# Eight identity matmuls in TensorE's pause of a graph-attention edge phase

**Profiler page.** One profiled execution on the slowest core, in us unless ns is written; L12 is line 12 of the kernel. 1 busy time (PEld: TensorE's weight loads), 2 busy tenths in 40 slices (PEclk: granted clock), 3 DMA queues, 4 the chain that ended last, 5 costly groups with the idle time before them and its releaser, 6 DMA issues.

```text
span 2738.9 us, 44245 instructions
## 1 busy us (share of the span) xinstructions
PE 1710.1 (62%) x9388; PEld 1241.5 (45%) x9389; DVE 1866.9 (68%) x7817; ACT 1093.6 (40%) x3476; POOL 1615.5 (59%) x1586
## 2 busy tenths in 40 slices
PE   3466666666666613208887507878878777874191
PEld 2255455554544412105555405556565555664061
DVE  8888887887877786792222427778877778786351
ACT  3143444444433311121212007777776777771020
POOL 0455565655555588887777766656556566620425
PEclk7788887888887856656778657889898989895596
DMA  4223332333347640001000133323333335842253
GB/s 115 80 72 81 84 85 74 85 80 79 79 81 75 66 109 2 2 2 3 3 2 2 3 86 96 89 77 95 84 86 82 84 89 82 84 42 62 74 166 117
DMA packets 164195, 189.03 MB, mean 69 GB/s; under 512 B 89142, under 2 KB 130592, under 8 KB 163961
## 3 DMA queue, kind: packets, MB, share of 16 engines
q0 software_dynamic: 66816, 141.22, 26.0%
q1 hardware_dynamic: 83702, 31.43, 4.8%
q10 hardware_dynamic: 13444, 13.93, 1.6%
HBM read 156.49 MB, written 28.88 MB: 68 GB/s over the span
## 4 chain that ended last, share of the span: by engine, by line
DVE 29%; PE 28%; issue 22%; POOL 8%; DMA 7%; DVEq 4%; ACT 1%; SPq 0%; POOLq 0%; ACTq 0%
POOL work L614 6%; PE bank L756 6%; PE bank L792 5%; DVE work L1685 5%; PE bank L937 4%; DMA work<-table_gnn,work 3%; PE bank L900 2%; DVE acc_all L1695 2%; DVE bank L1542 2%; PE bank L970 1%; DMA work<-edges_by_dst 1%; PE bank L1027 1%; DMA x_rows<-in_x_dram 1%; PE bank L1019 1%; PE bank L827 1%
## 5 line engine op out<-in xcount | busy, mean ns | idle before, releaser
L614 POOL DMA_INDIRECT work<-table_gnn,work x496 | 493.8, 996 | 448.4 <-PE bank L792 212.6
L599 POOL DMA_INDIRECT edges_by_src<-stage_pay,stage_pos x400 | 534.3, 1336 | 121.9 <-issue 115.8
L1685 DVE TENSOR_REDUCE work<-bank 125x4 f32<-125x512 f32 x496 | 305.1, 680 | 119.8 <-PE bank L840 119.6
L792 PE MATMUL bank<-work 128*125 128x257 f32 x992 | 301.3, 470 | 99.6 <-DVE work L1621 99.6
L1093 ACT ACTIVATE work<-bank 128x1 f32<-128x1 f32 (+5 forms) x675 | 160.8, 280 | 441.6 <-PE bank L884 149.1
L775 PE MATMUL bank<-acc_all,work 125*128 x992 | 222.3, 323 | 159.1 <-DVE work L1542 151.4
L792 PEld LDWEIGHTS bank<-work 128*125 128x125 f32 x992 | 229.7, 238 | 169.0 <-DVE work L1621 122.4
L638 POOL DMA_INDIRECT rows<-table_gnn,work x176 | 176.4, 1002 | 135.1 <-PE bank L756 67.7
L1542 DVE CUSTOM_DVE_ANT_0 bank<-work,bank 128x256 f32<-128x256 f32 x496 | 209.5, 423 | 48.2 <-DMA work<-table_gnn,work 40.4
L836 PE MATMUL bank<-work,ident_n 125*125 125x512 bf16 x496 | 205.4, 414 | 36.8 <-DVE work L1685 36.8
L638 POOL DMA_INDIRECT tmp_all<-table_gnn,work x160 | 160.5, 1003 | 95.1 <-issue 50.4
(11 more groups left out here) (488 smaller groups left out, 4048.6 us busy)
## 6 DMA issues: line engine op xcount, KB each, us to landing
work<-table_gnn,work POOLq DMA_INDIRECT x656
x_by_expert<-work ACTq DMA_DIRECT2D x1, 7168.0 KB, 27.0
tmp_all<-x_by_expert SPq DMA_DIRECT2D x14, 512.0 KB, 4.9
y_by_expert<-work SPq DMA_DIRECT2D x14, 512.0 KB, 3.2
edges_by_src<-stage_pay,stage_pos POOLq DMA_INDIRECT x400, 2.6
table_gnn<-rows ACTq DMA_DIRECT2D x1, 3295.9 KB
table_gnn<-rows ACTq DMA_DIRECT2D x1, 3137.2 KB
x_rows<-in_x_dram SPq DMA_DIRECT2D x1, 3125.0 KB
```

What stands on the lines that cost most here:

```text
L599: pool.indirect_dma_start(out=buckets[which], out_offset=bass.IndirectOffsetOnAxis(ap=stage_pos[par][:, c:c + 1], axis=0), in_=stage_pay[p ...
L614: pool.indirect_dma_start(out=far0[slot][:, j, 0:S0], out_offset=None, in_=table0, in_offset=bass.IndirectOffsetOnAxis(ap=ebuf0[slot].bitc ...
L792: mm = pe.matmul(bank[6 + k][0:BN, 0:S0], hot_w[:, j, :], far0[slot][:, j, 0:S0], start=(jj == 0), stop=(jj == SUB - 1))
L1685: dve.tensor_reduce(tile_max[slot % 2][:, j, :], bank[(slot * T1 + j) % 3][0:BN, :].rearrange("p (h e) -> p h e", h=H), AX.X, ALU.max).the ...
```

**Starting point.**

| What | Value |
| --- | --- |
| median of 3 executions | 2736.81 us (2734.01 to 2742.2) |
| the profiled execution's own time | 2740.64 us |
| its span | 2738.9 us |
| TensorE busy over the span | 1710.1 us, 62% |
| VectorE busy | 1866.9 us, 68% |
| ScalarE busy | 1093.6 us, 40% |
| GpSimd busy | 1615.5 us, 59% |
| mean granted TensorE clock over the span | 0.783 of full |
| TensorE, VectorE, ScalarE, GpSimd busy from 1800 to 1900 us | 81.02, 76.32, 73.75, 60.12 us |
| granted TensorE clock from 1800 to 1900 us | 0.89 |

**Computes.**

```python
alpha = alpha_src[row] + alpha_dst[col]
alpha = jax.nn.leaky_relu(alpha, negative_slope=0.2)
alpha_max = jax.ops.segment_max(alpha, row, num_segments=num_nodes)
alpha = jnp.exp(alpha - alpha_max[row])
alpha_sum = jax.ops.segment_sum(alpha, row, num_segments=num_nodes)
alpha = alpha / jnp.clip(alpha_sum[row], 1e-16)
messages = alpha[:, :, None] * x_h[col]
out = jax.ops.segment_sum(messages, row, num_segments=num_nodes)
```

**Patch.** A function `keep_busy` is added and called in each step of the second edge phase, between the second item of `sums1` and `own_scores`. It waits until VectorE has read all score banks of step `n`, and then issues eight bf16 matmuls, identity against the identity repeated four times (512 columns), into bank 0. Nothing reads their result; the next writer of bank 0 starts it anew.

```diff
+BUSY = 8
...
+            def keep_busy(n):
+
+                pe.wait_ge(S["max_read"], n * T1 + T1 + 3)
+                for _ in range(BUSY):
+                    pe.matmul(bank[0][:, :].rearrange("p (a n) -> p a n", a=4), ident_b[:, :],
+                              ident_b[:, :].unsqueeze(1).to_broadcast([128, 4, 128]), start=True, stop=True)
+
...
                 if had:
                     sums1(n - 1, before, 1)
+                keep_busy(n)
                 own_scores(n, slot)
                 if left >= 2:
                     turn_ad(n + 1, after, u + 1, 1 - par)
```

**After the run.** Run time went down by 1.5%.

| | Before | After |
| --- | --- | --- |
| median | 2736.41 us (2734.01 to 2742.2, 4 runs) | 2697.35 us (2689.74 to 2703.83, 4 runs) |
| span of the profiled execution | 2738.9 us | 2696.2 us |
| TensorE busy | 1710.1 us | 1718.1 us |
| mean granted clock of the span | 0.783 | 0.802 |

The ratio after to before is 0.9848, with a 95% interval of 0.9829 to 0.9867: 1.5% faster. The same stretches of the two traces put the gain in the second edge phase. From the own scores of the second step to those of the 29th the kernel before takes 718.0 us (start 1689.26 to 2407.28) and the changed one 671.2 us (1691.16 to 2362.39), 46.8 us less. What lies ahead of and behind this stretch came out 4.1 us longer together, though apart from the first and the last steps of the phase nothing was changed there (the phase itself began anywhere from 1636 to 1644 us in the five profiled kernels of this study).

The account below looks back on a forecast made before the run. The ring between VectorE and TensorE in the second edge phase was taken as the path: 1.9 us a step over 30 steps, 57 us, less 7 us, gives 50 us, or 2687 us, range 2668 to 2722 us.

Parts of the forecast that it names:

- the pause to be what lowers the granted clock: TensorE, ahead of the own scores in the second edge phase: idling 2.9 us a step lowers the clock to 0.50.
- the eight end inside the pause and add nothing to the path: Pause ahead of own scores: eight matmuls take 1.8 us at full clock, leave about 1.2 us idle, and delay nothing.
- VectorE does not swallow the gain: VectorE's wait for the first new scores, 3.9 us a step, exceeds the 1.9 us won, so the gain comes through.
- The gain of a cured step: Second edge phase: 1.4 us from the first sum plus perhaps 0.5 us around it, 1.9 us a step.
- The allowance for steps that are not cured: Second edge phase: 7 us off 57 us for steps where the clock still falls or another engine ends last.
- The other side: Clock falls nonetheless: eight at 1.2 GHz delay own scores in 30 steps, 18 us, to 2755 us; slower chance 0.04.

**Why the prediction was right, and where its terms were off.**

**The main cause.** In each step TensorE pauses until VectorE has the running maxima, and then computes the own scores of the edges, turns a table, makes two sums of messages and builds the new scores, for which VectorE waits. The forecast took the pause to be what lowers the granted clock. That held: eight matmuls in it whose result nobody reads keep the clock at 1.00 (2.4 GHz) through the two sums and the turns in most steps, and this way from own to new scores lies on the ring between the two engines that sets each step. Before, the clock fell to 0.50 (1.2 GHz) in 26 places between 1700 and 2400 us, for 153.6 us; with the eight it fell in 10, for 44.3 us. That is 109.3 us less at half speed; half of it, 54.7 us, is an estimate of what matmuls would save had TensorE been busy in all of it. Measured were 46.8 us from the second of the 31 steps of this edge phase to the 29th, and 1.5% of the kernel (ratio 0.9848, 0.9829 to 0.9867).

**That it is the work and not the instructions** is shown by the same eight matmuls, at the same place and behind the same wait, with 16 columns instead of 512: 2740.69 us against 2741.12 us of the kernel before, ratio 1.0005 (0.999 to 1.002). With four of 512 columns the ratio was 0.9931 and with twelve 0.9808.

**The step "the eight end inside the pause and add nothing to the path" held.** They took 1.89 us (1.8 us forecast), and 1.47 us of the pause stayed idle (1.2 us forecast), where 3.2 us had been. VectorE still ended last before the own scores in every step but one, at the turn of the unrolled loop, where they began 0.24 us behind its last operation and not the usual 0.06 us.

**The step "VectorE does not swallow the gain" held.** Its wait for the first new scores fell from 3.9 to 2.1 us a step, so that it still waited: the time from own scores to new scores fell by 48.5 us over the 27 steps from the second to the 28th, and the stretch that holds them by 46.8 us.

**The gain of a cured step was under-sized.** The forecast was 1.9 us: 1.4 us for the first sum and 0.5 us for what lies around it. The way from own scores to first new scores took 8.2 us on average before (222.1 over 27) and about 5.8 us in a step whose clock stayed up, 2.4 us less. The 1.4 us of the one sum that was taken from the rows was a low case: in many steps that sum took 3.83 us, not 3.40 us, the next one up to 2.75 us instead of 2.02 us, and the small matmuls between the sums gained too (0.68 us for four of them before, 0.44 us after).

**The allowance for steps that are not cured was too small.** The forecast took 7 us off for them. Had all 27 steps run at about 5.85 us, 64 us would have come (222.1 less 158); 47 us came, so 17 us were missing. Of the 27, 21 were at full clock on this way and 6 were not. Some of those followed pauses with the same 1.47 us idle as in cured steps; two stood by a late gather, for which VectorE waited 3.2 us in the longest case, and TensorE 3.8 us; VectorE's two waits are 4.0 us together. So 57 less 7 us was forecast for 30 steps and 64 less 17 us came over 27: the mechanism was right, but that the sum comes out near is in part luck, since the two errors nearly cancel. Forecast were 50 us for the kernel; measured were 39 us between the medians and 42.7 us between the profiled spans.

**The other side did not come.** It supposed that the clock falls already while the eight run, so that they take 3.5 us and delay the own scores, to 2755 us. In the changed kernel one of them took 377 to 380 ns from start to end in every step of the phase, the duration at full clock. They start right behind a sum, with the clock at 1.00, and every fall behind this pause between 1700 and 2400 us began after the own scores had started.

**Where the rest lies.** With twelve matmuls, which leave 0.60 us idle in most steps, the falls behind the pause were gone from 1700 to 2400 us, and those that stayed stood at the turn of the loop (a stop of about 3.3 us) and at late gathers (stops of 3.3 to 4.3 us). Twelve are also too long for three of the steps, those at the turn of the loop: there the own scores began 1.1 to 2.0 us behind VectorE's last operation, against 0.06 us elsewhere. A kernel that runs faster also asks for its gathers sooner: VectorE waited for them 2.1 us between 2250 and 2400 us before, 4.0 us with eight and 9.7 us with twelve. No run here changed the gathers, so that this limits the further gain is read from the trace, not shown by an experiment. Also open is what decides between steps with the same idle time: with eight, 1.47 us idle went ahead of falls at 1864 and 1891 us and of none in the steps around 2050 us.

The Trainium skill, in TensorE: Matmul & The Clock Gate, section "HAM oscillation — how this bites in real kernels", says of a loop with a long wait between bursts of matmuls that the wait brings the clock down, so that each burst starts at the slow rate. This case's trace agrees in part. The clock fell in 26 places between 1700 and 2400 us, in nearly every step, where the waits of the skill's example are 3 to 5 us long and the pause here was mostly 3.2 us. But falls followed pauses with 2.33 us idle too (four matmuls) and, in some steps, with 1.47 us (eight), and in 19 of the 26 places the burst behind the pause began at 1.00 and was slowed in its course.

**What to carry to other kernels.**

Where a pause of TensorE is followed by slow matmuls on the path, look at the granted clock there in stretches of 1 us before looking at the operations: the same sum took 3.4 to 3.8 us or 2.0 us. Matmuls without a use can hold the clock, if they start right behind the work before the pause, end before the pause does in every step (eight did within 0.2 us, twelve came up to 2.0 us late in three steps), and write a bank that nobody needs at the time. It is their work that counts, not that they are issued: eight of 16 columns changed nothing. Price the gain from many steps rather than one, and count the steps in which another stop, a turn of a loop or a late gather, brings the clock down all the same.

**What the runs showed of the hardware.**

The fall mostly came late. In the step that the prediction was read from, TensorE idled from about 1898.7 to 1901.9 us at a granted clock of 1.00, and the 0.50 began only at about 1903.2 us, during the matmuls behind the pause. So it was, at or behind the start of the own scores, in 19 of the 26 places before. In five the fall began in the last 0.6 us of the pause, as at 1927 us, where the own scores start at 1927.45 us, and in two in the longer stop at the turn of the loop, as at 1842 us, where TensorE did nothing from about 1840.1 to 1843.67 us:
```profile
1842.00:1843.00 1.00, 0.00 (x0) 0.50 0.00 0
1927.00:1928.00 1.00, 0.55 (x16) 0.56 0.24 82
```
A pause well under the one before was enough in some steps: with 2.32 us idle (four matmuls) the first sum still took 3.83 us, with 1.47 us (eight) 3.39 us in one step and 2.02 us in the next. Idle time ahead of a burst and the clock in it are therefore not tied by one number in these traces; the share of slow steps falls as the pause is filled, from 25 of 27 with nothing in it to 19 with four matmuls, 6 with eight and 3 with twelve.
